# Test-time memory of layer 1: preparation by chunks of 512 tokens inside the rounds, and the output gate's products after them

### What does this kernel compute?

```python
k = _causal_dwconv(hidden @ Wk.T, ckw, ckb)       # 32 channels each, 4 taps
v = _causal_dwconv(hidden @ Wv.T, cvw, cvb)
q = _causal_dwconv(hidden @ Wq.T, cqw, cqb)
alpha = (sigmoid(hidden @ aW.T + ab) * 0.1).mean(-1)
eta = (sigmoid(hidden @ eW.T + eb) * 0.9 + 0.05).mean(-1)
theta = (softplus(hidden @ tW.T + tb) * LR).mean(-1)
for c0 in range(0, S, 64):                        # 32 rounds, one after the other
    g = _grad_fn(W_state, k[:, sl], v[:, sl]) * GRAD_SCALE
    gn = maximum(norm(g, axis=-1, keepdims=True), EPS)
    g = g * minimum(MAX_GRAD_NORM / gn, 1.0)
    # Sm = eta * Sm - theta * g ; Wm = (1 - alpha) * Wm + Sm, for each token
    (S_state, W_state), Wtraj = scan(step, (S_state, W_state), xs)
    outs.append(W2t @ silu(W1t @ q))              # with each token's own weights
out = retrieved @ Wo.T
out = out * rsqrt(mean(out * out, -1) + EPS) * norm_g
return out * (hidden @ gW.T + gb)                 # the gate

# beside it, on the same hidden: relu between two _mole layers
gates = softmax(x @ Rw)                           # 3 experts of rank 8
_mole = x @ W + b + SCALING * sum_e (gates_e * (x @ A_e)) @ B_e
```

### What does the change do?

The preparation is cut into four chunks of 512 tokens, 8 rounds each. Only chunk 0 is prepared ahead of round 0. The pieces of chunk c + 1 are spread over rounds 8c to 8c + 6 by a function `prepare` on each of the three engines: on TensorE between the second product of the retrieval and the update, on ScalarE at the end of the round, on VectorE at two places (while GpSimd takes the power, and ahead of the wait for the update). The experts' transposes move into rounds 24 to 27. The scan of the third array is folded into the second scan, on partitions 96 to 127 (`top`). Softplus is taken of all tokens at once, laid on 128 partitions by 512 columns. GpSimd zeroes by chunks and no longer waits for xn. ScalarE loads the sigmoid's table ahead of the rounds. The gate's four products move behind the rounds, into the banks of the mean square, and VectorE reads them from PSUM with the bias added in the same instruction. The loads for layer 2 are issued at round 26 and no longer at round 8.

```diff
 # tt_sp
             sp.wait_ge(S("tt_packed"), 1)
+            sp.wait_ge(S("tt_rows"), 1)
 ...
             for n in range(2, NM):
                 sp.wait_ge(S("tt_state"), n - 1)
+                if n % NC8 == 0:
+                    sp.wait_ge(S("tt_packed"), n // NC8 + 1)
+                    sp.wait_ge(S("tt_rows"), n // NC8 + 1)
 ...
-                if n == 8:
+                if n == 26:
                     at_early_sp(sp)
 # tt_pe
+            def mean_e(c, bank):
+                pe.wait_ge(S("tt_sig"), c + 1)
+                nc.tensor.matmul(PS[:, bank], tt_mask[0:64, 0:P], ck(tt_gate, c)[0:64], start=True, stop=True).then_inc(S("tt_me"), 1)
 ...
+            def rates(c, bank):
+                pe.wait_ge(S("tt_theta"), 1)
 ...
+                for i in range(NC8):
+                    m = nc.tensor.matmul(PS[tok, bank, i:i + 1], tt_th[r, i * MC:(i + 1) * MC], tt_mask[r, 2 * P:2 * P + 1], start=True, stop=True)
 ...
+            def gates(c):
+                pe.wait_ge(S("tt_oln"), c + 1)
+                nc.tensor.matmul(PS[:, c], tt_gw, ck(xn, c), start=True, stop=True).then_inc(S("tt_og"), 1)
+            def prepare(n):
+                c, k = n // NC8 + 1, n % NC8
+                if c < NCH:
+                    if k == 0:
+                        mean_e(c, 4)
+                    if k == 1:
+                        mean_a(c, 5)
+                    if k == 2:
+                        tokens(c, 6)
+                    if k == 3:
+                        rates(c, 4)
+                    if k == 4:
+                        key_query(c, 7)
+                elif k < 4:
+                    experts_turn(k)
+            mean_e(0, 0)
+            mean_a(0, 1)
 ...  # the experts' 16 products
+            tokens(0, 2)
+            key_query(0, 5)
+            rates(0, 4)
 ...  # in grad(n)
                 if ret:
                     ret(2)
-                if n == 0:
-                    pe.wait_ge(S("mo_zT"), NCH)
-                if n < 2:
-                    gates(n)
+                prepare(n)
                 pe.wait_ge(S("tt_u"), n + 1)
 ...  # behind the rounds
             hidden(1, 0)
+            for c in range(NCH):
+                gates(c)
+            hidden(1, 1)
             second(0)
             second(1)
-            hidden(1, 1)
 # tt_act
+            def prepare(n):
+                c, k = n // NC8 + 1, n % NC8
+                if c < NCH:
+                    if k == 1:
+                        keep_e(c, 4)
+                    if k == 2:
+                        keep_a(c, 5)
+                        queries(c)
+                    if k == 3:
+                        keep_tokens(c, 6)
+                        features(c)
+                    if k == 4:
+                        rows_c(c)
+                    if k == 5:
+                        rows_ab(c)
+                    if k == 6:
+                        rows_s(c)
+                elif 1 <= k < 5:
+                    experts_turned(k - 1)
 ...
-            act.wait_ge(S("tt_packed"), 1)
-            nc.scalar.activation(ck(tt_G, k), PS[:, 4 + k], ACT.Identity, bias=v("gb")).then_inc(S("tt_gate"), 1)
 # tt_dve
+            def scan_y(c):
+                dve.wait_ge(S("tt_scan"), 2 * c + 1)
+                nc.vector.tensor_tensor_scan(ck(tt_Y, c), ck(tt_a, c), ck(tt_X, c), 0.0, ALU.mult, ALU.add).then_inc(S("tt_scan"), 1)
 ...
+            def prepare(n, j):
+                c, k = n // NC8 + 1, n % NC8
+                if c < NCH:
+                    if k < 2:
+                        conv(c, 2 * k + j)
+                    if k == 2 and j == 1:
+                        starts(c)
+                    if k == 3:
+                        scan_y(c) if j else scan_x(c)
+                    if k == 4:
+                        weighted(c, 1 - j)
+                    if k == 5:
+                        mixed(c, 7) if j else ends(c)
+                    if k == 6:
+                        squares(c) if j else square(c)
+                    if k == 6 and j:
+                        packed(c)
 ...  # gate(c)
-                nc.vector.tensor_tensor(ck(tt_o, c), ck(tt_o, c), ck(tt_G, c), ALU.mult).then_inc(S("tt_ogated"), 1)
+                nc.vector.scalar_tensor_tensor(out=ck(tt_o, c), in0=PS[:, c], scalar=v("gb"), in1=ck(tt_o, c), op0=ALU.add, op1=ALU.mult).then_inc(S("tt_ogated"), 1)
 ...  # in grad(n)
+                prepare(n, 0)
                 dve.wait_ge(S("tt_clip"), n + 1)
 ...
+                prepare(n, 1)
                 dve.wait_ge(S("tt_upd"), n + 1)
```

More of the change, by code:

```diff
@@ L2099, in chunks, with part, of @@
             return buf[rows].rearrange("p (n t) -> p n t", t=MC)
-        lo, hi = slice(0, 32), slice(64, 96)
+        lo, hi, top = slice(0, 32), slice(64, 96), slice(96, 128)
+        NC8 = CH // MC
+        s0, end = slice(0, 1), slice(MC - 1, MC)
+        def part(buf, rows, c):
+            return ck(buf, c)[rows].rearrange("p (n t) -> p n t", t=MC)
+        def of(c):
+            return slice(NC8 * c, NC8 * (c + 1))
         tok = slice(0, MC)
@@ L2145, in tt_pe @@
[L2145 to L2162, removed]
@@ new lines, in tokens @@
+            def tokens(c, bank):
+                pe.wait_ge(S("tt_conv"), c + 1)
+                if c:
+                    pe.wait_ge(S("tt_tokens"), c)
+                for i in range(NC8):
+                    m = nc.tensor.transpose(PS[tok, bank, i * MC:(i + 1) * MC], part(tt_c, slice(0, 64), c)[:, i], ident[0:64, 0:64])
+                m.then_inc(S("tt_turned"), 1)
+            def rates(c, bank):
+                pe.wait_ge(S("tt_theta"), 1)
+                r = slice(32 * c, 32 * c + 32)
+                if c:
+                    pe.wait_ge(S("tt_ee"), c + 1)
+                for i in range(NC8):
+                    m = nc.tensor.matmul(PS[tok, bank, i:i + 1], tt_th[r, i * MC:(i + 1) * MC], tt_mask[r, 2 * P:2 * P + 1], start=True, stop=True)
+                m.then_inc(S("tt_nth"), 1)
@@ L2166, in tt_pe, with key_query, experts_turn @@
+            def key_query(c, bank):
+                pe.wait_ge(S("tt_q0"), c + 1)
+                if c:
+                    pe.wait_ge(S("tt_read"), c)
+                for i in range(NC8):
+                    m = nc.tensor.matmul(PS[tok, bank, i * MC:(i + 1) * MC], part(tt_c, lo, c)[:, i], part(tt_q0, lo, c)[:, i], start=True, stop=True)
+                m.then_inc(S("tt_kq"), 1)
+            def experts_turn(c):
+                pe.wait_ge(S("mo_zg"), 1)
                 o = 64 * (c % 2)
@@ L2332, in tt_act @@
[L2332 to L2351, removed]
@@ L2364, in tt_act @@
                 nc.scalar.activation(mo_zT0[o, c // 2], PS[o, 4 + c // 2], ACT.Copy).then_inc(S("mo_zT"), 1)
-            act.wait_ge(S("mo_w_in"), 16 * 7)
-            def gates(c):
-                act.wait_ge(S("tt_packed"), 1)
-                act.wait_ge(S("tt_og"), c + 1)
-                k = (c + 2) % NCH
-                nc.scalar.activation(ck(tt_G, k), PS[:, 4 + k], ACT.Identity, bias=v("gb")).then_inc(S("tt_gate"), 1)
+            def prepare(n):
[17 more added lines that the diff above has]
+                    experts_turned(k - 1)
+            act.wait_ge(S("tt_w_in"), 16 * 5)
+            nc.scalar.preload_act_table_set("sigmoid_and_others")
+            for c in range(NCH):
+                inputs(c)
+                sigmoids(c)
+                if c == 1:
+                    keep_e(0, 0)
+                if c == 2:
+                    keep_a(0, 1)
+            for c in range(NCH):
+                thetas(c)
+            nc.scalar.preload_act_table_set(LN_EXP_SET)
+            act.wait_ge(S("tt_th"), NCH)
+            nc.scalar.activation(tt_spl, tt_th, ACT.Abs).then_inc(S("tt_sp"), 1)
+            act.wait_ge(S("tt_sp"), 1)
+            nc.scalar.activation(tt_spl, tt_spl, ACT.Exp, scale=-1.0).then_inc(S("tt_sp"), 1)
+            act.wait_ge(S("tt_sp"), 2)
+            nc.scalar.activation(tt_spl, tt_spl, ACT.Ln, bias=1.0).then_inc(S("tt_sp"), 1)
+            queries(0)
+            keep_tokens(0, 2)
+            features(0)
+            rows_c(0)
+            rows_ab(0)
+            rows_s(0)
+            act.wait_ge(S("mo_sub"), 1)
+            nc.scalar.activation(mo_g0, mo_g0, ACT.Exp).then_inc(S("mo_exp"), 1)
+            nc.scalar.preload_act_table_set("sigmoid_and_others")
             def relu(q, m):
@@ L2421, in grad @@
                     ret(1)
-                if 1 <= n < 1 + NCH:
-                    gates(n - 1)
+                prepare(n)
             def ret(n, p, pair, j):
@@ new lines, in square, with squares, weighted @@
+            def square(c):
+                dve.wait_ge(S("tt_tokens"), c + 1)
+                kt = tt_gp[tok, of(c), G_kt:G_kt + 32]
+                st(nc.vector.tensor_tensor(tt_k2[tok], kt, kt, ALU.mult))
+            def squares(c):
+                nc.vector.tensor_reduce(tt_gp[tok, of(c), G_k2:G_k2 + 1], tt_k2[tok], AX.X, ALU.add).then_inc(S("tt_k2"), 1)
+            def weighted(c, j):
```

(35 more changed lines are left out.)

216 lines of the change are left out of this document (115 added, 101 removed).

### What did one profiled run look like?

One profiled execution on the slowest core, in us unless ns is written; L12 is line 12 of the kernel. 1 busy time (PEld: TensorE's weight loads), 2 busy tenths in 40 slices (PEclk: granted clock), 3 DMA queues, 4 the chain that ended last, 5 costly groups with the idle time before them and its releaser, 6 DMA issues.

```text
span 4159.0 us, 122542 instructions
## 1 busy us (share of the span) xinstructions
PE 3726.5 (90%) x50710; PEld 2050.1 (49%) x50710; DVE 3085.1 (74%) x5230; ACT 2545.1 (61%) x3785; POOL 1259.3 (30%) x1089
## 2 busy tenths in 40 slices
PE   6789999999989999978788999999998798999998
PEld 2355555555555555545544555555554233333333
DVE  7788888888989898946545666766666777777772
ACT  6466666666666666645234555656554476767775
POOL 0566666655656566611000000000002021111121
PEclk8899999999999999986569999999999799999999
DMA  2122223223222222211100000000001301111100
GB/s 72 37 64 78 73 62 82 72 61 83 71 77 68 68 78 74 65 32 29 39 15 3 4 4 4 3 4 4 4 7 37 95 21 21 20 21 20 25 2 11
DMA packets 85534, 167.58 MB, mean 40 GB/s; under 512 B 23352, under 2 KB 37352, under 8 KB 83712
## 3 DMA queue, kind: packets, MB, share of 16 engines
q1 hardware_dynamic: 84737, 158.81, 14.6%
q10 hardware_dynamic: 223, 0.61, 0.1%
HBM read 40.89 MB, written 8.52 MB: 12 GB/s over the span
## 4 chain that ended last, share of the span: by engine, by line
PE 37%; issue 23%; POOL 19%; DVE 12%; ACT 6%; DMA 0%; POOLq 0%; SPq 0%; DVEq 0%; ACTq 0%
POOL arena L1428 9%; POOL arena L1432 7%; PE banks L1768 6%; PE banks L2939 5%; PE banks L1731 3%; ACT arena L3084 2%; PE banks L1749 2%; DVE arena L1938 2%; PE banks L2897 2%; PE banks L2913 2%; PE banks L1787 2%; POOL arena L1412 2%; DVE arena L1957 1%; DVE arena L1311 1%; DVE arena L3167 1%
## 5 line engine op out<-in xcount | busy, mean ns | idle before, releaser
L3167 DVE TENSOR_REDUCE arena<-banks 128x2 f32<-128x1024 f32 x512 | 613.9, 1223 | 201.5 <-PE banks L2904 95.2
L3084 ACT ACTIVATE arena<-banks 128x1024 f32<-128x1024 f32 x512 | 520.8, 1024 | 219.9 <-PE banks L2920 104.3
L1428 POOL TENSOR_TENSOR arena<-arena 128x512 f32<-128x512 f32 x384 | 424.8, 1128 | 633.3 <-DVE arena L1311 625.8
L1432 POOL TENSOR_TENSOR arena<-arena 128x1024 f32<-128x1024 f32 x192 | 533.0, 2776 | 15.1
L1938 DVE CUSTOM_DVE_ANT_0 arena<-arena,banks 128x512 f32<-128x512 f32 (+3 forms) x640 | 361.7, 602 | 142.2 <-issue 137.2
L960 PE MATMUL banks<-arena 128*128 128x512 f32 x768 | 371.1, 628 | 26.6 <-issue 14.1
L1876 ACT ACTIVATE arena<-banks 128x512 f32<-128x512 f32 (+3 forms) x320 | 168.7, 527 | 337.0 <-PE banks L1750 335.9
L2939 PE MATMUL banks<-arena 128*32 128x256 f32 x4096 | 334.3, 393 | 16.9 <-issue 11.6
L1868 ACT ACTIVATE arena<-arena 128x128 f32<-128x128 f32 (+15 forms) x256 | 328.7, 1285 | 13.9 <-DVE arena L1950 9.6
L1731 PE MATMUL banks<-arena 64*128 64x512 f32 (+3 forms) x1280 | 319.1, 574 | 6.6 <-issue 4.5
L2020 POOL COPY arena<-arena 128x512 f32<-128x512 f32 x32 | 19.7, 615 | 994.7 <-DVE arena L1964 994.7
(11 more groups left out here) (463 smaller groups left out, 7720.1 us busy)
## 6 DMA issues: line engine op xcount, KB each, us to landing
arena<-arena SPq DMA_DIRECT2D x768, 64.0 KB, 2.4
arena<-arena SPq DMA_DIRECT2D x96, 384.0 KB, 3.6
arena<-arena SPq DMA_DIRECT2D x96, 128.0 KB, 3.4
arena<-in_lf_wqkv SPq DMA_DIRECT2D x6, 1024.0 KB, 5.2
arena<-arena SPq DMA_DIRECT2D x8, 512.0 KB
arena<-features_k SPq DMA_DIRECT2D x30, 128.0 KB
arena<-features_q SPq DMA_DIRECT2D x15, 216.0 KB
arena<-in_lf_wqkv SPq DMA_DIRECT2D x6, 512.0 KB, 3.9
```

Of the source, the lines that this page charges most:

```text
L1428: nc.gpsimd.tensor_tensor(r[:, :, e * H2:(e + 1) * H2], q[:, j, :, (1 - e) * H2:(2 - e) * H2], s[:, j, 1, e * H2:(e + 1) * H2].unsqueeze(1 ...
L1432: nc.gpsimd.tensor_tensor(a, a, lf_rb, ALU.add).then_inc(S("lf_rot" + x), 1)
L3084: nc.scalar.activation(bi_PT[n % 4], PS[:, 2 * bi_slot("S", n):2 * bi_slot("S", n) + 2].rearrange("p a b -> p (a b)"), ACT.Exp).then_inc(S ...
L3167: nc.vector.tensor_reduce(bi_max[j % 2][:, t, :, c], PS[:, 2 * slot:2 * slot + 2], AX.X, ALU.max).then_inc(S("bi_mx"), 1)
```

### How fast was the old version?

| what | value |
|---|---|
| measured, median of 3 | 4159.6 us |
| the profiled execution: own time / span in the profile | 4160.74 / 4159.0 us |
| busy over the span | PE 90%, DVE 74%, ACT 61%, POOL 30% |
| last write of xn to the end of the packing | 1885.3 to 1937.3 us |
| first load of a round to the end of round 31 | 1937.35 to about 2145 us |
| rounds 0 to 31, from the first to the last VectorE product of a round | 1941.4 to 2143.1 us |
| stage after the rounds | about 2145 to 2216 us |

### What was predicted before the run?

Layer 1 was taken as a chain of preparation, 32 rounds and a TensorE-bound stage, nothing overlapping. The terms -33 + 15 + 4 = -14 us gave 4145 us, range 4134 to 4156.

### What happened to the run time?

New time over old: 0.9971, so close to no change.

The changed kernel takes 4143.35 us, the median of 6 runs (4136.23 to 4161.70), against 4158.49 us before (6 runs, 4151.91 to 4162.46). The ratio is 0.9971, 95% interval 0.9957 to 0.9985: 12 us faster, between 6 and 18.

What follows compares the result with a forecast made beforehand.

Steps and rivals of the forecast that it cites:

- first term: Preparation of layer 1: packing at about 1905, first sigmoid near 1907.5 instead of 1941.1, 33 us gained.
- the first two terms: Layer 1: preparation 33 us shorter, the 32 rounds 15 us longer.
- Stages in a row: Layer 1: preparation, 32 rounds and the stage after overlap nothing, so what leaves the chain is gained in full.
- The preparation: Ahead of round 0: large steps cost about a quarter, some 25 short ScalarE operations about 17 us; 33 us gained.
- The rounds: 32 rounds: TensorE pieces beyond its 0.91 us idle before the update lengthen them, 15 us in all.
- mostly hide behind the same delay: Rounds: VectorE's pieces of 0.6 to 1.1 us mostly hide behind the delay that TensorE's pieces cause.
- The stage behind the rounds: After the rounds, TensorE busy 68.2 of 71 us: four gate products add about 1.1 us each, say 4.
- The other side: VectorE's pieces add to TensorE's delay, first packing takes 30 us: about 4170 us; slower by over 0.2% given 0.05.

### Why was the prediction right, and where its terms were off?

The kernel became 12 us faster (ratio 0.9971, 0.9957 to 0.9985) because preparing only the first 512 tokens ahead of the rounds took 28.3 us from a chain on which nothing overlaps (from xn to the first product of round 0: 56.1 to 27.8 us), and 13.6 us of that were given back in the rounds, 4.3 us in the stage behind them. That sums to -10.4 us; the forecast was -33, +15 and +4, -14 us. The gain came for the reason forecast; the sum is nearer to the measurement than its first term, because the first two terms were both put too large and have opposite signs, which is luck.

**Stages in a row.** The prediction took preparation, rounds and the stage behind them as one chain, so that the sum of three differences is the difference of the kernel. The traces agree: layer 1 went from 330.7 to 320.9 us. With the preparation put in a better order and nothing else, its 7.4 us left layer 1 whole, and the rounds stayed within 0.3 us.

**The preparation, the term that was mis-sized.** The large steps fell to a quarter as forecast (a scan from 4.42 to 1.22 us), and the third scan of the kernel before, another 4.4 us, is gone. But 33 us were forecast and 28.3 came. The estimate counted some 25 short operations of ScalarE and passed over the order on the other engines: on TensorE the experts' 16 products were queued ahead of the transposes, waited 5.3 us for ScalarE's last copy of the learning rates' inputs, and then took 7.0 us at the low clock, while VectorE stood idle for 8.5 us. A kernel with four things moved shows what that order cost: these products ahead of that wait, chunk 0's means ahead of the last chunk's products, the last step of softplus forward in VectorE's order, and two copies to VectorE. Its experts' products took 4.2 us and nothing waited for them, and its preparation 20.4 us. The runs do not say how much each of the four gave. Nor did the idle time slow the experts' products, as far as the runs show: the clock fell about 8 us behind xn in both kernels, in the second while TensorE was busy, and 2.9 of the 4.2 us ran ahead of the fall. With the four moves the kernel took 4140.4 us, ratio to before 0.9950 (0.9930 to 0.9970).

**The rounds, right in size, half right in cause.** The forecast counted what each TensorE piece has beyond the 0.91 us in which TensorE waits for the update's vector: 1.1 us for a mean (2.07 us), 0.85 for the rates, 15 us in all; 13.6 were measured. For the means and for the experts' transposes the cause holds: cut into halves, the transposes cost next to nothing (7.33 to 6.47 us a round, 6.45 without any piece), and a round with half a mean took 6.76 us where a full one made it 7.47. For the rates it does not, and for key times query only in part: with TensorE's pieces cut to an eighth, the round with the rates still took 7.46 us, and the next fell from 7.37 to 6.95. That VectorE's pieces "mostly hide behind the same delay" was the step that failed there. A scan of 1.2 us stood where GpSimd computes a power on 64 numbers, and the power took 1.40 instead of 0.54 us. Of these 0.86 us, 0.52 pass before VectorE itself is done with the scan, and 0.34 more before the power ends, since the two do not run side by side. A weighted query of 0.68 us in that place made the power take 1.04 us and the round 6.95; an instruction of 0.67 us with one input in PSUM left them at 0.54 and 6.45. In the round with the rates the two arms of the wait, TensorE's pieces and VectorE's vector, were equally late, so TensorE's part of the sum came out right there by luck. With the convolution, the scans and the weighted queries moved to where GpSimd has nothing to do, and the two scans in two rounds, the scans cost 0.15 us each and the rounds fell by another 4.0 us, from 209.6 to 205.7.

**The stage behind the rounds.** Forecast: four products on a busy TensorE, 4 us. The trace showed 77.7 against 72.9 us. Weighted with the granted clock, the stage is 67.3 us long at full clock against 63.1, so about 4.3 us come from the products; the four take 3.7 us on TensorE, and cut to an eighth they gave back 2.5 us at full clock, so what makes up the rest stays open. The remaining 0.6 us are time at 1.2 GHz, which differs between executions of the same instructions: the stage took 71.8 to 77.7 us in eleven profiles with this order of work, 72.9 and 80.0 in two of the one before. Moved alone in the kernel before, the gate's products made layer 1 1.6 us longer, although the clock was higher behind the rounds: by the trace that part of the change is a loss, which the preparation pays for. Its single run, 4166.6 us against 4171.4 of the kernel before, does not show the loss.

**The other side.** The prediction's strongest way to a slower kernel had VectorE's pieces add to TensorE's delay. They did not add where a full mean stood beside them: doubling the convolution there cost 0.1 to 0.3 us of a possible 1.2 in four rounds. In rounds 0 and 1, where VectorE's arm was the later one or carried the experts' weights as well, it cost 0.8 and 0.9 us. The two run on different arms of one wait, and the later of them counts.

**Going further.** With the preparation reordered and TensorE's pieces halved the kernel took 4140.7 and 4140.9 us in two sets of runs, 0.9942 and 0.9949 of the kernel before. Beside the second set the changed kernel took 4149.5 us (4142.1 to 4164.4 in 11 runs, against 4137.3 to 4142.9 in 5), though the intervals of the two ratios overlap (0.9936 to 0.9962 and 0.9945 to 0.9982). Reordering the preparation alone measured as well, 4140.4 us. Layer 1 is 304.9 and 307.4 us in two profiles of the version with both, against 320.9. With GpSimd's gap kept clear as well it is 297.9, of which, against the 304.9, 4.0 us are saved in the rounds and 3.0 by the clock behind them; the runs put that version at 4140.5 us, ratio 0.9960 (0.9947 to 0.9974), and do not tell it apart from the others.

### What carries over to other kernels?

Where a serial preparation feeds a serial loop, prepare only what the first rounds need and put the rest into the loop in pieces no longer than the wait that they fill; two halves in two waits cost little where one whole does not fit (here 0.0 to 0.2 us against 0.9 to 1.0). Count each wait by both arms that end in it, here TensorE's own queue and the vector from VectorE and GpSimd, and keep VectorE instructions with two inputs in SBUF, or fast copies, away from the moment in which a small GpSimd instruction is on the chain. In what stands ahead of the loop, look for products that nobody waits for, queued in front of those that everybody waits for.

### What did the runs show of the hardware?

GpSimd and VectorE block each other in SBUF, whichever comes first. A power on 64 numbers took 0.54 us alone, 0.99 beside a VectorE instruction with two SBUF inputs of 0.74 us, 1.04 beside one of 0.68 and 1.40 beside a scan of 1.21. Beside one of 0.67 us with an input in PSUM it took 0.54. A copy of 32 x 8 numbers took 2.54 us beside a memset of 2.65 that had begun before it. The first convolution step, a tensor_scalar of 96 x 512, took 1.22 us beside GpSimd's memsets and 0.55 with them moved away; in one profile in which it began ahead of the memset it took 0.54, and that memset 1.68 instead of 1.42. The Trainium skill, "SBUF — State Buffer", section "SBUF: two separate sides", says that the two engines share one port pair as an exclusive lock for the whole instruction, for VectorE's two-port modes and for two SBUF inputs against a GpSimd operation that reads SBUF. The trace agrees, with the numbers above.

TensorE's granted clock is not a matter of its own idle time alone. In the preparation of the changed kernel it fell to half 2.5 us into 5.3 us without work, but with the preparation reordered it fell there too, after TensorE had been busy for 8.35 of 8.45 us. Behind the rounds it fell after 10.23 us of 10.23 busy, and it stood at 0.53 for 11 us and at 0.51 for 32 us, with TensorE busy for 11.0 and 31.4 us of them. The instructions of the 11 us had 1.00 in the kernel before with the gate's products alone moved, and those of the 32 us had 0.79 in the other profile of the same kernel. The Trainium skill, "TensorE: Matmul & The Clock Gate", section "What's actually happening", describes a gate that activity releases. By these figures of busy time the trace does not agree with it, and the measurement stands; what takes the clock down stays open.
